# Mixture-of-experts stage with four weight sets, splits two experts ahead, tile buffers chosen by a register's parity, and the experts taken in another order

## The diff under test

There are four sets of raw and split weights in place of one raw and two split ones; the loop takes four experts per pass. The raw weights of an expert are fetched four experts ahead, the bias rows three ahead, and the splits are done two ahead, one piece in each of an expert's first tiles (behind them where it has fewer). `xT`, `hps`, `hid`, `hidh`, `hidl` and `ops` have two halves, and a tile uses the one that its number's lowest bit names, held in a register, so that the operands of the matmuls, Gelus and copies have addresses from registers. Gelu now waits only for the second layer of two tiles before. The experts are taken with the group as the fastest index (expert 0 of all four groups, then expert 1, ...) in place of group by group.

```diff
+SETS = 4
+AHEAD = 2
...
+        raw = [raw] + [[sb(f"raw1_set{k}", [P, M]), sb(f"raw1r_set{k}", [P, M]), sb(f"raw2_set{k}", [P, KM * D])] for k in range(1, SETS)]
+        s_raw = [s_raw] + [[sem(f"raw_weights{i}_in_set{k}") for i in range(3)] for k in range(1, SETS)]
...
+        w1h = [sb(f"w1h{i}", [P, M], F16) for i in range(SETS)]
...
-        xT = sb("xT", [P, len(XCOL), P], F16)
+        XT = len(XCOL) * P
+        xT = sb("xT", [P, 2 * XT], F16)
         HALF = M // 2
-        hid = [sb(f"hid{i}", [P, HALF]) for i in range(2)]
-        hidh = [sb(f"hidh{i}", [P, HALF], F16) for i in range(2)]
-        hidl = [sb(f"hidl{i}", [P, HALF], F16) for i in range(2)]
+        hid = [sb(f"hid{i}", [P, 2 * HALF]) for i in range(2)]
+        hidh = [sb(f"hidh{i}", [P, 2 * HALF], F16) for i in range(2)]
+        hidl = [sb(f"hidl{i}", [P, 2 * HALF], F16) for i in range(2)]
         part = sb("part", [P, RING * D])
...
+        def over_tiles(eng, body, piece=None):
+            with eng.Fori(0, GE // SETS) as e_set:
+                for q in range(SETS):
+                    e = e_set * SETS + q
+                    if q % 2 == 0:
+                        both = eng.value_load(spans[0:1, bass.ds(e, 1)], min_val=1, max_val=SPAN * MAXT + SPAN - 1)
+                        first, count = both // SPAN, eng.snap(both % SPAN, min_val=1, max_val=SLOTS)
+                    else:
                         first = first + count
+                        count = eng.value_load(n_tile[0:1, bass.ds(e, 1)], min_val=1, max_val=SLOTS)
+                    before = e_set * SETS + (q - 1) if q else (e + GE - 1) % GE
+                    to_split = (q + AHEAD) % SETS, e_set + (q + AHEAD) // SETS + 1
+                    if piece is None:
+                        body(q, (q + SETS - 1) % SETS, e, before, first, to_split)
+                        with eng.If(count > 1):
+                            with eng.Fori(1, count) as j:
+                                body(q, q, e, e, first + j, None)
+                    else:
+                        body(q, (q + SETS - 1) % SETS, e, before, first, to_split, 0)
+                        with eng.If(count > 1):
+                            body(q, q, e, e, first + 1, to_split, 1)
+                            with eng.If(count > 2):
+                                with eng.Fori(2, count) as j:
+                                    body(q, q, e, e, first + j, None)
+                        with eng.If(count < 2):
+                            piece(q, e, to_split, 1)
+                        piece(q, e, to_split, 2)
...
+            for e in range(SETS - 1):
+                load_bias(e, e)
+            for e in range(1, SETS):
+                for step in range(3):
+                    load_raw(sp, io, e, step, raw[e], s_raw[e])
+
+            def feed(q, e, n_steps):
+                for step in range(n_steps):
+                    sp.wait_ge(s_wl, e * 3 + (step + 1))
+                    load_raw(sp, io, (e + SETS) % GE, step, raw[q], s_raw[q])
+                first = sp.value_load(tile0[0:1, bass.ds(e, 1)], min_val=0, max_val=MAXT)
+                sp.wait_ge(s_l1[1], first + 1)
+                load_bias((q + SETS - 1) % SETS, (e + (SETS - 1)) % GE)
+
+            with sp.Fori(0, GE // SETS - 1) as e_set:
+                for q in range(SETS):
+                    feed(q, e_set * SETS + q, 3)
+            for q in range(SETS):
+                feed(q, GE - SETS + q, 3 if q < AHEAD else 0)
...
-            def layer1(par, i, g):
+            def layer1(q, i, g, side):
                 pe.wait_ge(s_h[i], g + 1)
                 if i == 0:
                     pe.wait_ge(s_xt, 2 * g + 1)
+                at = [side * XT + P * k for k in range(len(XCOL))]
                 for c in range(CH):
-                    o = hps[i][:, P * c:P * c + P]
+                    o = hps[i][:, bass.ds(side * BANK + P * c, P)]
                     col = slice(P * (CH * i + c), P * (CH * i + c) + P)
-                    terms = ((w1h[par][:, col], xT[:, 0, :]), (w1h[par][:, col], xT[:, 1, :]),
-                             (w1l[par][:, col], xT[:, 0, :]), (w1hr[par][:, col], xT[:, 2, :]),
-                             (w1lb[par][0:KB, col], xT[0:KB, 3, :]))
+                    terms = ((w1h[q][:, col], xT[:, bass.ds(at[0], P)]), (w1h[q][:, col], xT[:, bass.ds(at[1], P)]),
+                             (w1l[q][:, col], xT[:, bass.ds(at[0], P)]), (w1hr[q][:, col], xT[:, bass.ds(at[2], P)]),
+                             (w1lb[q][0:KB, col], xT[0:KB, bass.ds(at[3], P)]))
                     for k, (w, x) in enumerate(terms):
                         if i == 0 and c == 0 and k == 3:
                             pe.wait_ge(s_xt, 2 * g + 2)
                         mm = nc.tensor.matmul(o, w, x, start=(k == 0), stop=(k == len(terms) - 1))
                 mm.then_inc(s_l1[i], 1)
 
-            def layer2(par, i, g):
+            def layer2(q, i, g, side):
                 pe.wait_ge(s_hl[i], g + 1)
                 for c in range(CH):
-                    col = slice(P * c, P * c + P)
                     wcol = slice(D * (CH * i + c), D * (CH * i + c) + D)
                     for a, w in ((hidh, w2h), (hidh, w2l), (hidl, w2h)):
-                        mm = nc.tensor.matmul(ops[:, 0:D], a[i][:, col], w[par][:, wcol],
+                        mm = nc.tensor.matmul(ops[:, bass.ds(side * BANK, D)], a[i][:, bass.ds(side * HALF + P * c, P)],
+                                              w[q][:, wcol],
                                               start=(i == 0 and c == 0 and a is hidh and w is w2h),
                                               stop=(i == 1 and c == CH - 1 and a is hidl))
                 mm.then_inc(s_l2[i], 1)
...
+                now = pe.snap(g % 2, min_val=0, max_val=1)
+                last = pe.snap((g + 1) % 2, min_val=0, max_val=1)
+                layer1(q, 0, g, now)
                 transpose_x(g + 1)
                 pe.wait_ge(s_ev, g + 1)
-                layer2(par_before, 0, g)
-                layer1(par, 1, g)
-                layer2(par_before, 1, g)
+                layer2(q_before, 0, g, last)
+                layer1(q, 1, g, now)
+                layer2(q_before, 1, g, last)
...
+            def gelu(i, g, side):
+                act.wait_ge(s_l1[i], g + 2)
+                act.wait_ge(s_l2[i], g + 1)
+                full = hps[i][:, bass.ds(side * BANK, HALF)]
+                nc.scalar.activation(hidh[i][:, bass.ds(side * HALF, HALF)], full, ACT.Gelu, scale=1.0 / WSCALE)
+                nc.scalar.activation(hid[i][:, bass.ds(side * HALF, HALF)], full, ACT.Gelu, scale=1.0 / WSCALE).then_inc(s_h[i], 1)
+
+            def tile(q, q_before, e, before, g, to_split, k=None):
+                now = act.snap(g % 2, min_val=0, max_val=1)
+                nxt = act.snap((g + 1) % 2, min_val=0, max_val=1)
+                if k == 0:
 
                     act.wait_ge(s_table, e + 1)
                     nc.scalar.activation(unit_gelu[:, :], unit[:, :], ACT.Gelu).then_inc(s_table, 1)
-                    act.wait_ge(s_l1[1], g + 1)
-                    split_high(1 - par, e + 2, 0)
-                act.wait_ge(s_l1[0], g + 2)
-                act.wait_ge(s_l2[0], g + 1)
-                gelu(0, g)
-                act.wait_ge(s_l1[1], g + 2)
-                copy_x(g + 1)
-                act.wait_ge(s_l2[1], g + 1)
-                gelu(1, g)
-                if new:
-                    split_high(1 - par, e + 2, 1)
-
-            def close(par, e):
-                split_high(1 - par, e + 2, 2)
+                gelu(0, g, now)
+                act.wait_ge(s_l1[1], g + 1)
+                copy_x(g + 1, nxt)
+                if k is not None:
+                    split_high(to_split, k)
+                gelu(1, g, now)
+
+            def piece(q, e, to_split, k):
+                split_high(to_split, k)
...
-                act.sem_inc(s_h[i], 1)
+                act.sem_inc(s_h[i], 2)
...
+                low(0, g, now)
+                evacuate(g, r_put, before, last)
+                if k is not None:
+                    split_low(e + AHEAD, to_split, k)
+                low(1, g, now)
...
+    turn = (np.arange(E)[None, :] * G + np.arange(G)[:, None]).reshape(GE)
...
-        "W1": a(L0_ffn_W1).reshape(GE * D, M), "b1": a(L0_ffn_b1).reshape(GE, M),
-        "W2": a(L0_ffn_W2).reshape(GE, KM, P, D).transpose(0, 2, 1, 3).reshape(GE, P, KM * D),
+        "W1": a(L0_ffn_W1).transpose(1, 0, 2, 3).reshape(GE * D, M), "b1": a(L0_ffn_b1).transpose(1, 0, 2).reshape(GE, M),
+        "W2": a(L0_ffn_W2).transpose(1, 0, 2, 3).reshape(GE, KM, P, D).transpose(0, 2, 1, 3).reshape(GE, P, KM * D),
...
```

More of the change, by code:

```diff
@@ L704, in _ @@
             act.wait_ge(s_comb, 1)
-            nc.scalar.copy(mask_f[:], mask[:].rearrange("p t g e -> p (g e) t")).then_inc(s_mf, 1)
+            nc.scalar.copy(mask_f[:].rearrange("p (e g) t -> p e g t", g=G), mask[:].rearrange("p t g e -> p e g t")).then_inc(s_mf, 1)
```

(146 more changed lines are left out.)

## The computation

```python
h = patch_embedding(x); h = concatenate([h, text_embedding(x_txt)])
h = h + attention(layernorm(h))
xf = layernorm(h).reshape(-1, 192)
gw = topk_gates(xf @ Wg + bg, 2)                  # [n, 4]
ew = topk_gates(einsum("nd,gde->nge", xf, We) + be, 4)   # [n, 4, 8]
combine = gw[:, :, None] * ew
for g in range(4):
    t = gelu(einsum("nd,edm->enm", xf, W1[g]) + b1[g][:, None, :])   # m = 768
    o = einsum("enm,emd->end", t, W2[g]) + b2[g][:, None, :]
    y = y + einsum("end,ne->nd", o, combine[:, g, :])
return h + y
```

## The kernel as it stood

| | kernel before |
|---|---|
| median of 3 runs | 1052.04 us |
| the profiled execution's own time | 1053.18 us |
| its span in the trace | 1051.4 us |
| mean granted TensorE clock | 0.897 |
| busy PE / DVE / ACT / POOL | 893.3 / 708.5 / 623.3 / 483.5 us |
| expert stage, first to last matmul | about 430 to 1021 us |

### One profiled run, no edit

One profiled execution on the slowest core, in us unless ns is written; L12 is line 12 of the kernel. 1 busy time (PEld: TensorE's weight loads), 2 busy tenths in 40 slices (PEclk: granted clock), 3 DMA queues, 4 the chain that ended last, 5 costly groups with the idle time before them and its releaser, 6 DMA issues.

```text
span 1051.4 us, 35814 instructions
## 1 busy us (share of the span) xinstructions
PE 893.3 (85%) x12455; PEld 832.7 (79%) x12456; DVE 708.5 (67%) x1793; ACT 623.3 (59%) x1405; POOL 483.5 (46%) x370
## 2 busy tenths in 40 slices
PE   3869999999994497899999999999999998787770
PEld 2757888787894386799989999998998997776760
DVE  1457777777576899666676666767667667776761
ACT  0366666566522210677776777767677777776760
POOL 3011111111000000687767868777776885554662
PEclk7869999999995555899999999999999998998985
DMA  9300000000031210656564554646455447777756
GB/s 238 78 1 2 0 0 0 0 0 0 15 99 52 85 65 5 181 104 145 116 153 78 119 111 70 151 80 163 73 119 135 92 87 186 198 192 188 185 128 217
DMA packets 55127, 102.76 MB, mean 98 GB/s; under 512 B 9584, under 2 KB 33719, under 8 KB 54716
## 3 DMA queue, kind: packets, MB, share of 16 engines
q0 software_dynamic: 30912, 37.57, 21.4%
q1 hardware_dynamic: 22972, 63.99, 19.5%
q10 hardware_dynamic: 1216, 0.84, 0.2%
HBM read 79.17 MB, written 23.20 MB: 97 GB/s over the span
## 4 chain that ended last, share of the span: by engine, by line
PE 41%; DVE 4%; issue 4%; ACT 3%; DMA 2%; DVEq 2%; ACTq 1%; SPq 1%; POOL 0%; POOLq 0%
PE hps L1122 20%; PE ops L1131 19%; ACT w2h L1165 3%; PE xps L1106 3%; DMA w1lb<-b1s_d 1%; DVE w2l L1221 1%; DVE part L1241 1%; DMA ysum<-yb_d 1%; DVE hidl L1233 1%; DVEq L1006 1%; DVEq L1011 1%; ACT hid L1175 1%; ACTq L1011 0%; DVE w1l L1221 0%; DVEq L1241 0%
## 5 line engine op out<-in xcount | busy, mean ns | idle before, releaser
L1122 PE MATMUL hps<-xT,w1h 128*128 128x128 f16 x1836 | 257.3, 222 | 34.5 <-DMA w1lb<-b1s_d 21.3
L1131 PE MATMUL ops<-w2h,hidh 128*128 128x192 f16 x924 | 230.5, 249 | 11.0 <-DVE part L1241 11.0
L1058 POOL DMA_INDIRECT xg<-xrow_d,get_at x162 | 166.3, 1027 | 157.7 <-DVE get_at L1261 103.9
L1174 ACT ACTIVATE hidh<-hps 128x384 f16<-128x384 f32 x306 | 151.0, 493 | 135.8 <-PE ops L1131 118.3
L1131 PE MATMUL ops<-w2l,hidh 128*128 128x192 f16 x924 | 229.8, 249 | 0.0
L1131 PE MATMUL ops<-w2h,hidl 128*128 128x192 f16 x924 | 229.5, 248 | 0.0
L1233 DVE TENSOR_TENSOR hidl<-hid,hidh 128x384 f16<-128x384 f32 x306 | 170.2, 556 | 80.4 <-ACT hid L1175 60.7
L1122 PE MATMUL hps<-xT,w1lb 66*128 66x128 f16 x918 | 205.7, 224 | 0.0
L1122 PE MATMUL hps<-xT,w1hr 128*128 128x128 f16 x918 | 203.7, 222 | 0.0
L1122 PE MATMUL hps<-xT,w1l 128*128 128x128 f16 x918 | 203.2, 221 | 0.0
L1122 PEld LDWEIGHTS hps<-xT,w1h 128*128 128x128 f16 x1836 | 151.6, 100 | 44.0 <-issue 25.7
(11 more groups left out here) (204 smaller groups left out, 1873.1 us busy)
## 6 DMA issues: line engine op xcount, KB each, us to landing
raw<-in_W SPq DMA_DIRECT2D x33, 576.0 KB
raw<-in_W SPq DMA_DIRECT2D x33, 384.0 KB
raw1r<-in_W SPq DMA_DIRECT2D x66, 192.0 KB
arena<-in_xpT SPq DMA_DIRECT2D x9, 384.0 KB, 22.4
xg<-xrow_d,get_at POOLq DMA_INDIRECT x162
xrow_d<-xrow SPq DMA_DIRECT2D x1, 2176.0 KB, 7.0
ya_d<-h SPq DMA_DIRECT2D x1, 1632.0 KB, 5.3
yb_d<-xn SPq DMA_DIRECT2D x1, 1632.0 KB, 5.9
```

Source lines behind the costliest of these rows:

```text
L1058: pool.indirect_dma_start(xg[:, XROW * r:XROW * r + XROW], None, d["xrow"][:, :], bass.IndirectOffsetOnAxis(ap=get_at[:, r:r + 1], axis=0) ...
L1122: mm = nc.tensor.matmul(o, w, x, start=(k == 0), stop=(k == len(terms) - 1))
L1131: mm = nc.tensor.matmul(ops[:, 0:D], a[i][:, col], w[par][:, wcol], start=(i == 0 and c == 0 and a is hidh and w is w2h), stop=(i == 1 and ...
L1174: nc.scalar.activation(hidh[i][:, :], hps[i][:, 0:HALF], ACT.Gelu, scale=1.0 / WSCALE)
```

## Measured

The edit cost 7.0% of the run time.

The kernel after takes 1124.3 us (median of 4 runs, 1123.39 to 1127.49) beside 1053.31 us of the kernel before (median of 4): the ratio is 1.0698, 95% interval 1.0668 to 1.0727. The profiled execution's span is 1121.6 us. The change lengthened the kernel by some 71 us, and 70 of them lie in the expert stage: its first and last transposes are 660.7 us apart, before 590.7 us.

The account below looks back on a forecast made before the run. The prediction took TensorE to bound the expert stage's first part, 430 to 850 us. From 1052 us it took 70 for better feeding and added 20 for register addresses: 1002 us, stated as 1003 us, range 980 to 1105 us.

Parts of the forecast that it names:

- the late stage had up to 70 us to give: Expert stage: its matmuls take 521 us at the density of 600 to 650 us, against 591 now; at most 70 gained.
- mixing small experts among large ones helps: Behind 850 us, small experts follow each other and TensorE waits 21.3 us for bias rows; mixing counted within the 70 us.
- addresses computed once per tile hide: Register addresses for both layers' matmuls, computed once per tile and reused, hide on TensorE's queue; 20 us charged for what shows.
- the two buffers take away short waits: First 420 us of the expert stage: TensorE's short waits for ScalarE's copy and VectorE's evacuation go; it idles 13 us there.
- The rival: Each of a tile's 48 matmuls computes its own addresses, 154 to 185 us in all, about 1150 us; slower given 0.37.

## Review

### Why the prediction was wrong

**The main cause.** The forecast was 1003 us, within 980 to 1105, faster as the likelier way; measured were 1124.3 us, 71 us slower than the kernel before. The kernel after is slower because choosing the buffer half by a register makes TensorE's own instruction queue the limit at the start of each tile. With nothing but such addresses (always zero) in the kernel before it took 1114.95 us against 1051.8 us, 63 us more, and its usual tile, from one to the next, 3.90 us against 3.42. The second cause is the size of the loop body: with it shortened on ScalarE and VectorE the kernel after came down from 1124.3 to 1083.85 us, 40 us. The two make 103 of the 108 us that lie between the kernel after and the same kernel without parity halves (1016.52 us). The four weight sets, the lead and the new order together earn 35 us. 63 + 40 - 35 = 68 us, beside 71 measured.

**That the late stage had up to 70 us to give.** The sum took off all 70. The direction was right. With four sets, lead and order but no parity halves the late stretch is busy 128.3 of 133 us at full clock (before: 138.3 of 171 us, clock 0.91), and 35 us go, half of the bound. The bound counted all tiles at the pace of undisturbed ones, 3.41 us; 49 of the 153 steps between tiles still take 3.6 us or more there, some 30 us above that pace. Most of these tiles also hold a piece of a weight split; that the splits are the reason was not tried.

**That mixing small experts among large ones helps.** Alone it does not: with the new order in the kernel before the time was 1.0003 of before (0.9976 to 1.003), with the waits for bias rows at 20.8 us instead of 21.3. So the gain needs the sets and the lead; whether the order adds to it once they are there was not tried.

**That addresses computed once per tile hide, with 20 us charged for them.** This is the step that failed: 63 us, not 20. The condition was met: 22 register operations per tile for 48 matmuls. They did not hide. Two numbers had been compared, 32 to 35 ns for an operation and 66 ns for a weight load and matmul, as if the queue had the difference free all the time. The trace shows otherwise: in one ordinary tile the first five matmuls, with fused register operations (the profile's FUSED_REGOPS) of 42 to 52 ns in four of their five steps, took 0.64 us instead of 0.28, or some 0.09 us more for each such operation. Its duration understates what it takes of the queue. The Trainium skill, "Perfetto Trace Analysis", section "Per-instruction lifecycle: what the profiler-reported window actually captures", says that for a sequencer's own instruction only the execution is reported, not the decoding, the semaphore wait or the pushing. The 0.09 us beside the 42 to 52 ns fit that; no run here shows what the rest is.

**That the two buffers take away short waits.** The waits did go: before, TensorE waited 11.0 us for VectorE's evacuation and 8.3 us for ScalarE's copy, in 43 short waits (none over 0.9 us), and in the kernel after only the seven holes are left of either:

```profile
PE ops L1131 <- DVE part L1241: 11.0, 21, 0.9
PE hps L1122 <- ACT xT L1171: 8.3, 22, 0.5
```

Nothing of it can be seen in the time. The kernel without parity halves has tiles of 3.41 us, so TensorE was already fed in the ordinary tile.

**The rival (each of 48 matmuls computes its own addresses, about 1150 us).** Its time was within 26 us of the measured one by luck. TensorE's queue does fall behind, as it says, but by 22 operations and not 48, at 0.4 to 0.5 us a tile and not 1.0 to 1.2; and 40 us of the loss were from something that no sentence named.

**What was not in the sum.** The loop body: four experts instead of two, a body of its own for an expert's second tile, and register operations for each operand. ScalarE's expert stage grew from 84 to 300 instructions of the built program, and at each of the seven back edges (the branches from the loop's end to its start) its sequencer stood for 2.8 to 5.3 us (once from the branch at 570.7 to the next instruction at 575.2 us) and soon once more, with 41 instruction packets instead of 2; TensorE lost 31.9 us in seven holes. The Trainium skill, "Runtime: NRT & Kernel Launch", section "Instruction fetch mechanics", states that a taken branch whose target isn't in the instruction memory any more forces a fetch before execution goes on; the trace agrees, with 4.5 us for that one. Behind six of the holes TensorE's granted clock was 0.50 (1.2 GHz), for some 22 us of work in all, and with the shorter body there was none of this; by my estimate from these 22 us that is 11 us more, 43 in all beside the 40 measured.

### What to carry to other kernels

Before buffers of an engine that is the bottleneck are chosen at run time, look whether it waits at all in the ordinary tile: here it did not, and addresses from a register cost 63 us. Judge a tensor engine by matmuls passed per stretch, not by its busy share: 743 and 670 matmuls showed the same 49 of 50 us. When a loop is unrolled further, count each engine's instructions, and look at the instruction queue of the DMA view and at waits on "issue" behind the back edge; an engine off the critical path (ScalarE, 55% busy) can stop the one that is on it. And take large changes apart: the four weight sets, with their lead and the new order, were 3.4% faster, hidden under a part that cost 108 us.

### What the runs showed of the hardware that I had not expected

- A fused register operation of 42 to 52 ns in TensorE's queue delayed the matmul behind it by about 0.09 us where four of five matmuls had one ahead; single ones of 32 ns among many matmuls cost nothing that shows.
- The costs of two groups of register operations did not add: 0.24 and 0.47 us a tile alone, 0.49 us together.
- A back edge with instruction fetch held ScalarE 2.87 us and then 4.45 us more, while the DMA engines moved 301 GB/s of data; from 582 to 585 us, when TensorE ran again, they moved nothing, and its granted clock was 0.50.
